# A graph network kernel: three gathered blocks on TensorE instead of four, mended rows by a product, and norms group by group

## The chip, the cores and the metric

The kernel runs on one core of a Trainium2 chip. The metric is the device time of one execution in microseconds; before the change it is 6759.45 us, the median of three runs (6757.0 to 6761.1). Engines: TensorE (PE), VectorE (DVE), ScalarE (ACT), GpSimd (POOL), and the queue of SyncE (SP), which only starts transfers.

## The reference

A graph of 6250 nodes with 64 channels and 200000 edges sorted by target. First three attention layers (GATv2, 4 heads of 16 channels), then one GIN layer with batch norm, each around a residual sum:

```python
h = relu(layernorm(x))
for each of 3 layers:
    xl, xr = h @ Wl, h @ Wr
    s = leaky_relu(xl[src] + xr[dst], 0.2)
    e = einsum('eho,ho->eh', s, a)
    alpha = softmax of e over the edges of one target
    h = segment_sum(xl[src] * alpha, dst) + b     # relu after layers 1 and 2
x = x + h
h = relu(layernorm(x))
msg = relu(h[src] + edge_attr @ W_edge.T + b_edge)
u = (h + segment_sum(msg, dst)) @ W1.T + b1
u = relu(gamma * (u - mean) * rsqrt(var + eps) + beta)
out = x + u @ W2.T + b2
```

## The kernel before

**Tiling.** The sorted edges are cut into 128 runs, one per partition, of J = 1568 edges. An edge loop walks all runs side by side in TURNS = 98 turns of G = 16 edges per partition, so a turn handles 16 blocks of 128 edges. There are four such loops, one per attention layer (l = 0, 1, 2) and one for the GIN layer. Nodes lie as 128 partitions x B = 49 blocks, taken in GROUPS = 7 groups of GB = 7 blocks.

**One turn.** For each block the 128 source rows (xl, 68 floats: 64 channels and 4 head sums) must come into the tile sb_xl. Two ways share the 16 blocks: POOL starts one indirect DMA per block for the first GD = 12 (`turn_gathers`, the helper's line is L489, table xl_table in memory), and PE fetches the last GE = 4. For a PE block it multiplies a one-hot matrix (which group of seven nodes a source is in) with the whole node table, kept in SBUF as two parts, 14 products of 476 columns (L577), then VectorE picks one of the seven rows in three steps of copy_predicated (L1066), and ScalarE copies it to sb_xl. SHARES splits the PE blocks into two halves q = 0 and 1 with their own semaphores. The one-hot matrices come from memory as bf16 and ScalarE widens them (`widen`); in layer 0 VectorE builds them from codes (L1059) and SP stores them for later loops. The other inputs of a turn are marks (the targets' xr rows, spread along the run by a scan, L1105).

VectorE's order in an attention turn is written by hand: s (L1126, waits for the gathers, for both PE halves and the xr scan), leaky relu times a (L1128), the head sums (L1130, L1131), the running maximum (L1133) and the exponents' arguments (L1135, L1136), the first pick, the multiply of the rows by their weights (L1157; its weights w_turn lie in PSUM, written by ScalarE at L767, and it frees sb_xl for the turn after the next), the other picks, and three scans of the running sums (L1108) for the next rows. ScalarE makes three exponentials (L767 w_turn, L752 the same values into v_in as denominators, L753 the decay factors in PSUM), copies into v_in and hands the running sums out (turn_out), which SP stores as state_rows. In a layer's last turn the multiply is L1141 and waits for all three exponentials. a_turn and w_turn lie in PSUM tile pB.

POOL may run ahead: sb_xl and the indices have two buffers, and a turn's gathers wait for the multiply of the turn two before (s_used).

**After a loop.** A node's result is the row of its last edge. Nodes whose run of edges crosses partitions must be mended: POOL gathers each partition's first run end (sb_local, one gather), `run_ends` combines it with the carries of earlier partitions (PE transposes, scans, exponentials) into sb_mend, POOL scatters sb_mend over the rows in memory, waits for it, and then gathers the 49 node blocks (sb_hot_f as node_rows). Per group VectorE divides, adds the bias and floors (L1245 to L1251), PE turns h and multiplies it by the next layer's weights (L588, L594), ScalarE copies XL and XR, SP stores both tables, and POOL scatters the marks (49 scatters, L493).

**After the third layer** the residual sum L1264, the layer norm (`layernorm`, L923 to L933) and the sum with b_edge (L1269) each run over all 49 blocks at once, SP stores the whole table in one transfer (L465), and VectorE cuts the table into its two parts (L1088 to L1090), adds b2 to x (L1273) and clears s_run. The GIN turn is shorter: picks, two scans, and the sum L1291 with the edge product (L631).

**The end.** After the GIN loop mending is the same with agg_rows (the sum L1310). L1314 adds each group to h, PE multiplies by W1 (L650), and only after all seven groups the mean is summed (L1323), the squares are taken around it (L900), the variance summed, the scale made, and seven groups go through relu (L906), W2 (L660, always into PSUM place pT) and the residual sum (L1343).

## Time and profile before

| | us |
|---|---|
| median of 3 runs | 6759.45 |
| the profiled execution | 6757.4 |
| its span, first to last instruction | 6755.6 |
| busy: PE, DVE, ACT, POOL | 5450.6, 4935.6, 4595.7, 4898.8 |

| stage | from - to, us |
|---|---|
| prologue | 0 - 236 |
| edge loop of layer 0 | 236 - 1764 |
| nodes, tables, marks | 1764 - 1922 |
| edge loop of layer 1 | 1922 - 3391 |
| nodes, tables, marks | 3391 - 3549 |
| edge loop of layer 2 | 3549 - 5018 |
| nodes, layer norm, table | 5018 - 5163 |
| GIN edge loop | 5163 - 6626 |
| nodes, batch norm, output | 6626 - 6756 |

A row of the timeline gives the start, the length, the engine, the line, the operation with out<-in, how many were merged (x28), and in brackets how long the engine was idle before it and what released it; "issue" is time in which it waited for nothing that the profile shows. A row of "tile" or "lines" sums many of a kind. Gathers of POOL are one row each, DMA_INDIRECT, with the time POOL took to start the transfer, not the transfer's own.

### The profile page before, as it was taken

Reading aid. Unit: us, or ns where it says so; the run is one execution under the profiler, and the core shown is the slowest. Engines: PE = TensorE matmul, PEld = TensorE weight load, DVE = VectorE, ACT = ScalarE, POOL = GpSimd, SP = SyncE. Lnnn points to the kernel's source line nnn. Section 1 sums busy time; section 2 is a strip of 40 time slices with the busy share of each in tenths; the row PEclk is TensorE's granted clock in tenths of the full one; section 3 lists DMA queues with packets and bytes.
Section 4 is the critical chain, followed back from the end, with each engine's and each line's share of the span. In section 5 each row is a group of like instructions: output and inputs, shape, how many; then the busy total and the mean of one; then the engine's idle time right before and its main releaser. Section 6 shows DMA issues by size and latency. Waiting matters only on the chain.

```text
span 6755.6 us, 91069 instructions
## 1 busy us (share of the span) xinstructions
PE 5450.6 (81%) x22976; PEld 4419.1 (65%) x22976; DVE 4935.6 (73%) x7082; ACT 4595.7 (68%) x6094; POOL 4898.8 (73%) x5111
## 2 busy tenths in 40 slices
PE   2588888888568888888829888888855999999995
PEld 1477777777457777777727777777744777777773
DVE  7599999999558888888828888888864344443332
ACT  1488787878458888888818888888853555555553
POOL 3777777777677777777767777777765777777774
PEclk9999999999689999999959999999977999999996
DMA  9566666666335555555524555555532444444441
GB/s 375 173 219 218 218 217 219 215 217 217 111 120 161 164 167 164 161 165 167 160 62 157 161 168 166 161 161 167 167 113 85 133 135 133 131 131 131 134 135 37
DMA packets 419937, 1096.29 MB, mean 162 GB/s; under 512 B 162528, under 2 KB 182640, under 8 KB 415558
## 3 DMA queue, kind: packets, MB, share of 16 engines
q1 hardware_dynamic: 241298, 863.33, 35.6%
q0 software_dynamic: 164208, 181.25, 12.7%
q10 hardware_dynamic: 14404, 51.46, 1.9%
q14 instruction: 23, 0.19, 0.0%
q8 instruction: 4, 0.07, 0.0%
HBM read 710.50 MB, written 385.09 MB: 162 GB/s over the span
## 4 chain that ended last, share of the span: by engine, by line
POOL 45%; issue 26%; DVE 16%; ACT 8%; DMA 2%; PE 2%; ACTq 1%; DVEq 1%; POOLq 0%; SPq 0%
POOL sb_xl L489 40%; DVE pG L1066 4%; ACT sb_turn_out L668 3%; DVE sb_s_run L1108 3%; POOL sb_hot_f L489 3%; ACT sb_hot L668 2%; POOL marks L493 2%; DVE sb_s L1291 2%; PE pG L577 1%; DMA sb_xl<-xl_table,sb_idx 1%; ACT sb_v_in L668 1%; DVE sb_e_in L1130 1%; DVE sb_lr L1128 1%; DVE sb_s L1126 1%; DVE sb_mark L1023 1%
## 5 line engine op out<-in xcount | busy, mean ns | idle before, releaser
L577 PE MATMUL pG<-sb_xl_parts,sb_hot 128*128 128x476 f32 x21952 | 5115.2, 391 | 1011.1 <-ACT sb_xl L668 577.7
L489 POOL DMA_INDIRECT sb_xl<-xl_table,sb_idx x4704 | 4501.2, 957 | 1484.0 <-issue 1466.4
L577 PEld LDWEIGHTS pG<-sb_xl_parts,sb_hot 128*128 128x128 f32 x21952 | 4220.6, 195 | 1945.9 <-issue 1332.2
L1066 DVE COPY_PREDICATED pG<-sb_pick_turn,pG 128x408 f32<-128x408 int32 (+2 forms) x2352 | 1017.2, 434 | 938.4 <-ACT sb_pick_turn L668 815.3
L668 ACT ACTIVATE sb_hot<-sb_wide 128x1792 fp32r<-128x1792 bf16 x784 | 1317.2, 1693 | 94.7 <-ACT sb_turn_out L668 73.9
L1108 DVE TENSOR_TENSOR_SCAN sb_s_run<-pB,sb_v_in 128x272 f32<-128x272 f32 (+2 forms) x1075 | 1083.4, 1016 | 24.5 <-ACT sb_turn_out L668 4.0
L668 ACT ACTIVATE sb_turn_out<-sb_s_run 128x1088 f32<-128x1088 f32 (+1 forms) x392 | 835.5, 2131 | 2.6 <-DVE sb_s_run L1108 2.6
L668 ACT ACTIVATE sb_xl<-pG 128x136 f32<-128x136 f32 (+2 forms) x826 | 242.4, 296 | 715.4 <-DVE pG L1066 623.4
L1105 DVE TENSOR_TENSOR_SCAN pB<-sb_same_c,pB 128x1024 f32<-128x1024 f32 x294 | 671.9, 2285 | 0.1
L668 ACT ACTIVATE sb_v_in<-sb_v_g 128x1024 f32<-128x1024 f32 x291 | 597.1, 2052 | 0.0
L668 ACT ACTIVATE pB<-sb_mark 128x960 f32<-128x960 f32 x294 | 553.4, 1882 | 13.6 <-DMA sb_mark<-marks 1.3
L1126 DVE TENSOR_TENSOR sb_s<-sb_xl,pB 128x1024 f32<-128x1024 f32 x294 | 358.2, 1218 | 216.5 <-DMA sb_xl<-xl_table,sb_idx 214.8
L668 ACT ACTIVATE sb_same_c<-sb_same 128x960 f32 (+1 forms) x294 | 305.3, 1038 | 248.5 <-issue 139.1
L1130 DVE TENSOR_REDUCE sb_e_in<-sb_lr 128x64 f32<-128x1024 f32 x294 | 359.1, 1221 | 10.0
L1128 DVE SCALAR_TENSOR_TENSOR sb_lr<-sb_s,pB 128x1024 f32<-128x1024 f32 x294 | 358.8, 1220 | 10.1
L1157 DVE TENSOR_TENSOR sb_v_g<-sb_xl,pB 128x1024 f32<-128x1024 f32 x291 | 355.1, 1220 | 10.1
L767 ACT ACTIVATE pB<-sb_wf_arg 128x64 f32<-128x64 f32 x294 | 67.0, 228 | 423.9 <-DVE sb_wf_arg L1136 416.9
L868 ACT ACTIVATE sb_v_in<-sb_s 128x1024 f32<-128x1024 f32 x98 | 199.1, 2032 | 14.6 <-DVE sb_s L1291 1.7
L668 ACT ACTIVATE pB<-sb_same 128x544 f32 (+1 forms) x98 | 62.5, 638 | 211.1 <-DVE sb_s_run L1108 211.1
L493 POOL DMA_INDIRECT marks<-sb_XR,sb_first_edge x147 | 146.1, 994 | 71.1 <-issue 71.1
L668 ACT ACTIVATE sb_v_in<-sb_s_run 128x68 f32<-128x68 f32 (+1 forms) x389 | 125.7, 323 | 98.5 <-DVE sb_s_run L1108 98.5
L753 ACT ACTIVATE pB<-sb_wf_arg 128x576 f32<-128x576 f32 x294 | 186.9, 636 | 0.0
(201 smaller groups left out, 2267.5 us busy)
## 6 DMA issues: line engine op xcount, KB each, us to landing
sb_wide<-hots SPq DMA_DIRECT2D x294, 896.0 KB
state_rows<-sb_turn_out SPq DMA_DIRECT2D x294, 576.0 KB
sb_mark<-marks SPq DMA_DIRECT2D x294, 512.0 KB
sb_wide<-codes SPq DMA_DIRECT2D x98, 896.0 KB
hots<-sb_wide SPq DMA_DIRECT2D x98, 896.0 KB, 3.7
sb_xl<-xl_table,sb_idx POOLq DMA_INDIRECT x4704
marks<-sb_hot_f SPq DMA_DIRECT2D x32, 1568.0 KB
agg_rows<-sb_turn_out ACTq DMA_DIRECT2D x98, 512.0 KB
```

What stands on the lines that cost most here:

```text
L489: return pool.indirect_dma_start(out=dst, out_offset=None, in_=table, in_offset=bass.IndirectOffsetOnAxis(ap=index, axis=0))
L493: return pool.indirect_dma_start(out=table, out_offset=bass.IndirectOffsetOnAxis(ap=index, axis=0), in_=src, in_offset=None)
L577: product = pe.matmul(pG[:, a, 0:GB * TW], hot[k][:, m, a * P:(a + 1) * P], xl_part[part][:, m * GB * TW:(m + 1) * GB * TW], start=(m == 0 ...
L668: return act.activation(out, in_, ACT.Copy)
L868: act.activation(v_lin[:, :, 1:G1], s[:].rearrange("p g c -> p c g"), ACT.Relu).then_inc(s_lin_relu, 1)
L1066: return dve.copy_predicated(rows[:, :, 0:n], over(pick_turn[:, k, stage, lo:hi], n), rows[:, :, at:at + n])
L1105: dve.tensor_tensor_scan(xr_flat, same_c[:].rearrange(flat3), xr_flat, 0.0, ALU.mult, ALU.add).then_inc(s_xr, 1)
L1108: return dve.tensor_tensor_scan(s_run[:, lo:hi, :].rearrange(flat3), factors[:, 0:(hi - lo) * G1], v_in[:, lo:hi, :].rearrange(flat3), 0.0 ...
L1126: tt(s[:], xl[:, k, :, 0:C], xr.rearrange("p c g -> p g c"), ALU.add).then_inc(s_added, 1)
L1128: done(dve.scalar_tensor_tensor(out=lr[:], in0=s[:], scalar=0.0, in1=blocks(a_turn, G), op0=ALU.max, op1=ALU.mult)); steps_done()
L1130: done(red(e_turn.rearrange("p h g -> p g h"), lr[:].rearrange("p g (h o) -> p g h o", h=H), AX.X, ALU.add)); steps_done()
L1157: tt(v_g[:].rearrange("p g (h o) -> p g h o", h=H), xl_heads, weights, ALU.mult).then_inc(s_used[k], 1)
```

## The change

- SHARES becomes ((0, 2), (2, 3)): GE = 3, GD = 13. PE's second half is one block, so a turn has 42 products instead of 56 and 13 gathers instead of 12; one-hot matrices are three quarters as wide.
- The weights of the multiply (L1157, L1141) are read from v_denom, a part of v_in in SBUF; w_turn and its exponential go. In a layer's last turn the multiply waits for the weights alone, the first half of the sums is handed out while the second is scanned.
- Mended rows are no longer scattered into memory. VectorE spreads sb_mend over the blocks (`spread`), one PE product per group places it on the partition of its node (`fix_rows`), and a copy_predicated puts it over the gathered node rows (`fix_group`). POOL goes from the local gather straight to the node gathers. Two maps for it are made in the prologue (ten short VectorE instructions and one product) and a constant lane_no is loaded.
- After the third layer residual sum, layer norm, table part and store are done per group (`input_group`); ScalarE takes the squares and the two casts; the bias b is added to x ahead of the groups, b2 after the first two GIN turns.
- At the end the batch norm sums follow the groups: the squares are taken around the mean of the first group and corrected; the output products alternate between pT and pP.

```diff
-SHARES = ((0, 2), (2, 4))
+SHARES = ((0, 2), (2, 3))
...
-        w_turn = pB[:, at:at + H * G].rearrange("p (h g) -> p h g", h=H)
-        a_turn = pB[:, at + H * G:at + H * G + C]
+        a_turn = pB[:, at:at + C]
         pE = pB[:, 0:1024]
+        pF = pB[:, 512:512 + GB * V].rearrange("p (b v) -> p b v", b=GB)
+        spread_mend = XL
...
+            sp.dma_start(lane_no[:, :], t["lane_no"].partition_broadcast(P)).then_inc(s_const, 16)
...
-            sp.wait_ge(s_gin, 2)
-            sp.dma_start(xl_table.rearrange("(p b) c -> p (b c)", p=P), XL.rearrange("p b c -> p (b c)")).then_inc(s_tab_l, 16)
+            for g in range(GROUPS):
+                sl = slice(g * GB, (g + 1) * GB)
+                sp.wait_ge(s_gin, g + 1)
+                sp.dma_start(xl_table.rearrange("(p b) c -> p b c", p=P)[:, sl, :], XL[:, sl, :]).then_inc(s_tab_l, 16)
...
                 gather(local[:, :], state_rows, run_row[:, 0:1]).then_inc(s_local, 16)
-                pool.wait_ge(s_mend, l + 1)
-                pool.sem_inc(s_passed, 1)
-                scatter(state_rows, mend_row[:, 0:1], mend[:, :]).then_inc(s_mended, 16)
-                pool.wait_ge(s_mended, (l + 1) * 16)
-                pool.sem_inc(s_passed, 1)
                 for g in range(GROUPS):
                     for b in range(g * GB, (g + 1) * GB):
...
+            def fix_rows(l, g, n=V):
+                if g < 2:
+                    pe.wait_ge(s_mend, l * 2 + (g + 1))
+                    pe.sem_inc(s_passed, 1)
+                if g:
+                    pe.wait_ge(s_fixed, l * GROUPS + g)
+                    pe.sem_inc(s_passed, 1)
+                pe.matmul(pF[:, :, 0:n], fix_part[:, :], spread_mend[:, g * GB:(g + 1) * GB, 0:n], start=True, stop=True).then_inc(s_fix, 1)
...
-                if g:
-                    pe.wait_ge(s_final, g)
+                if g >= 2:
+                    pe.wait_ge(s_final, g - 1)
                 for i in range(GB):
                     b = g * GB + i
...
+            def hand_out_first(first_done, k):
+                act.wait_ge(s_first_sums, first_done)
+                copy(turn_out[:, k, :, 0:HALF * H], s_run[:, 0:HALF * H, 1:G1].rearrange("p v g -> p g v"))
...
-                act.activation(v_denom, wf_arg[:, 0], ACT.Exp)
...
-                act.activation(w_turn, wf_arg[:, 0], ACT.Exp).then_inc(s_w, 1)
+                act.activation(v_denom, wf_arg[:, 0], ACT.Exp).then_inc(s_w, 1)
...
+            def low_part(g):
+                act.wait_ge(s_left, g + 1)
+                copy(xl_part[1][:, g * GB * TW:(g + 1) * GB * TW], left).then_inc(s_parts, 1)
+            for g in range(GROUPS):
+                sl = slice(g * GB, (g + 1) * GB)
+                act.wait_ge(s_centred, g + 1)
+                act.activation(h[:, sl, :], XL[:, sl, 0:C], ACT.Square).then_inc(s_centred_sq, 1)
+                if g:
+                    low_part(g - 1)
+                act.wait_ge(s_std, 2 * g + 3)
+                act.activation(stat[:, 2, sl], stat[:, 1, sl], ACT.Sqrt).then_inc(s_std, 1)
+                act.wait_ge(s_gin, g + 1)
+                copy(xl_part[0][:, g * GB * TW:(g + 1) * GB * TW], XL[:, sl, :].rearrange("p b c -> p (b c)")).then_inc(s_high, 1)
+            low_part(GROUPS - 1)
...
+            def squares(g):
+                act.wait_ge(s_mean, 1)
+                act.wait_ge(s_uc, g + 1)
+                sl = slice(g * GB * P, (g + 1) * GB * P)
+                act.activation(zT[:, sl], uT[:, sl], ACT.Square, bias=bn[:, 2:3]).then_inc(s_sq, 1)
...
-                weights = over(w_turn.rearrange("p h g -> p g h"), O)
+                weights = over(v_denom.rearrange("p h g -> p g h"), O)
                 if last:
-                    dve.wait_ge(s_v, turn_all + 1)
+                    dve.wait_ge(s_w, turn_all + 1)
+                    dve.wait_ge(s_v, turn_all)
                     tt(v_heads, xl_heads, weights, ALU.mult).then_inc(s_used[k], 1)
                     dve.wait_ge(s_used[k], use + 1)
                     dve.wait_ge(s_f, turn_all + 1)
+                    dve.wait_ge(s_v, turn_all + 1)
                     dve.wait_ge(s_out, turn_all)
-                    scan_sums(f_flat, 0, HALF * H)
+                    scan_sums(f_flat, 0, HALF * H).then_inc(s_first_sums, 1)
...
+            def spread(lo, hi, n=V):
+                sl = slice(lo * GB, hi * GB)
+                tt(spread_mend[:, sl, 0:n], mend[:, 0:n].unsqueeze(1).to_broadcast([P, (hi - lo) * GB, n]),
+                   over(fix_block[:, sl], n), ALU.mult).then_inc(s_mend, 1)
+            def fix_group(l, g, n=V):
+                sl = slice(g * GB, (g + 1) * GB)
+                dve.wait_ge(s_nrow[g], (l + 1) * (16 * GB))
+                dve.sem_inc(s_passed, 1)
+                dve.wait_ge(s_fix, l * GROUPS + (g + 1))
+                dve.sem_inc(s_passed, 1)
+                dve.copy_predicated(node_rows[:, sl, 0:n], over(fix_mask[:, sl].bitcast(I32), n), pF[:, :, 0:n]).then_inc(s_fixed, 1)
+                dve.wait_ge(s_fixed, l * GROUPS + (g + 1))
...
+            done(tt(x[:], x[:], blocks(b_all[:, (LAYERS - 1) * C:LAYERS * C], B), ALU.add))
+            dve.memset(s_run[:], 0.0)
+            def left_part(g):
+                dve.wait_ge(s_high, g + 1)
+                dve.wait_ge(s_parts, LAYERS * GROUPS + g)
+                src = XL[:, g * GB:(g + 1) * GB, :].rearrange("p b c -> p (b c)")
+                tt(left, src, xl_part[0][:, g * GB * TW:(g + 1) * GB * TW].bitcast(F32), ALU.subtract).then_inc(s_left, 1)
+            def input_group(g):
+                sl = slice(g * GB, (g + 1) * GB)
+                fix_group(LAYERS - 1, g)
+                done(ts(recip[:, sl, :], node_rows[:, sl, C:V], 1e-16, None, ALU.add)); last()
+                done(dve.reciprocal(recip[:, sl, :], recip[:, sl, :])); last()
+                done(tt(h[:, sl, :].rearrange("p b (h o) -> p b o h", h=H),
+                        node_rows[:, sl, 0:C].rearrange("p b (o h) -> p b o h", h=H),
+                        recip[:, sl, :].unsqueeze(2).to_broadcast([P, GB, O, H]), ALU.mult)); last()
+                done(tt(x[:, sl, :], x[:, sl, :], h[:, sl, :], ALU.add)); last()
+                done(red(stat[:, 0, sl], x[:, sl, :], AX.X, ALU.add)); last()
+                done(ts(stat[:, 0, sl], stat[:, 0, sl], 1.0 / C, None, ALU.mult)); last()
+                centred = XL[:, sl, 0:C]
+                tt(centred, x[:, sl, :], over(stat[:, 0, sl], C), ALU.subtract).then_inc(s_centred, 1)
+                dve.memset(XL[:, sl, C:TW], 0.0)
+                if g:
+                    left_part(g - 1)
+                dve.wait_ge(s_centred, g + 1)
+                dve.wait_ge(s_centred_sq, g + 1)
+                done(red(stat[:, 1, sl], h[:, sl, :], AX.X, ALU.add)); last()
+                ts(stat[:, 1, sl], stat[:, 1, sl], 1.0 / C, EPS, ALU.mult, ALU.add).then_inc(s_std, 1)
+                dve.wait_ge(s_std, 2 * g + 4)
+                done(dve.reciprocal(stat[:, 3, sl], stat[:, 2, sl])); last()
+                done(dve.scalar_tensor_tensor(out=h[:, sl, :], in0=centred, scalar=0.0, in1=over(stat[:, 3, sl], C),
+                                              op0=ALU.max, op1=ALU.mult)); last()
+                tt(centred, h[:, sl, :], blocks(be_all[:, :], GB), ALU.add).then_inc(s_gin, 1)
...
+            done(tt(x[:], x[:], blocks(b2_all[:, :], B), ALU.add)); last()
...
+            spread(0, 1, C)
+            spread(1, GROUPS, C)
...
+                fix_group(LAYERS, g, C)
                 tt(h[:, sl, :], h[:, sl, :], node_rows[:, sl, 0:C], ALU.add).then_inc(s_z, 1)
-            u3 = uT.rearrange("c (b q) -> c b q", b=B)
-            z3 = zT.rearrange("c (b q) -> c b q", b=B)
-            def node_sum(v3, ready):
-                for g in range(GROUPS):
-                    dve.wait_ge(ready, g + 1)
-                    done(red(group_sum[:, g:g + 1], v3[:, g * GB:(g + 1) * GB, 0:P - 1], AX.XY, ALU.add))
-                done(red(group_sum[:, GROUPS:], v3[:, 0:LAST_PAD, P - 1], AX.X, ALU.add)); last()
-                done(red(bn[:, 0:1], group_sum[:, :], AX.X, ALU.add)); last()
-            dve.wait_ge(s_weights, 16 * 9)
-            node_sum(u3, s_uc)
-            ts(bn[:, 2:3], bn[:, 0:1], -1.0 / N, None, ALU.mult).then_inc(s_mean, 1)
-            dve.wait_ge(s_mean, 1)
-            node_sum(z3, s_sq)
-            ts(bn[:, 4:5], bn[:, 0:1], 1.0 / N, EPS, ALU.mult, ALU.add).then_inc(s_bnstd, 1)
+                if g:
+                    group_total(group_sum, u3, s_uc, g - 1)
+                if g == 1:
+                    last()
+                    ts(bn[:, 2:3], group_sum[:, 0:1], -1.0 / (GB * (P - 1)), None, ALU.mult).then_inc(s_mean, 1)
+                if g >= 2:
+                    group_total(group_sq, z3, s_sq, g - 2)
+            last_lane(group_sum, u3, s_uc)
+            last_lane(group_sq, z3, s_sq)
+            group_total(group_sq, z3, s_sq, GROUPS - 2)
+            group_total(group_sum, u3, s_uc, GROUPS - 1); last()
```

## Rows read from the trace of the kernel before

**Rows 1.** Windows: us, busy (count) of PE, PEld, DVE, ACT, POOL; clock, DMA, GB/s.

```profile
1922.00:3391.00 1469.00, 1279.32 (x5460) 1055.02 (x5459) 1313.28 (x1859) 1205.37 (x1652) 1101.39 (x1164) 0.95 0.51 162
5163.00:6626.00 1463.00, 1373.87 (x5768) 1070.40 (x5766) 591.40 (x870) 848.89 (x867) 1087.19 (x1153) 1.00 0.43 131
```

**Rows 2.** Timeline, one layer-1 turn: start us, us, instruction, [idle before it, releaser].

```profile
2507.63 0.94 POOL L489 DMA_INDIRECT sb_xl<-xl_table,sb_idx  x1 [0.30 <-issue]
...
2510.08 1.22 DVE L1126 TENSOR_TENSOR sb_s<-sb_xl,pB 128x1024 f32<-128x1024 f32 x1 [0.81 <-DMA sb_xl<-xl_table,sb_idx]
...
2515.74 1.22 DVE L1157 TENSOR_TENSOR sb_v_g<-sb_xl,pB 128x1024 f32<-128x1024 f32 x1
2516.36 0.94 POOL L489 DMA_INDIRECT sb_xl<-xl_table,sb_idx  x1 [0.30 <-issue]
...
2518.62 6.29 PE L577 MATMUL pG<-sb_xl_parts,sb_hot 128*128 128x476 f32 x28 [0.67 <-ACT sb_xl L668]
...
2525.00 1.22 DVE L1126 TENSOR_TENSOR sb_s<-sb_xl,pB 128x1024 f32<-128x1024 f32 x1 [0.80 <-DMA sb_xl<-xl_table,sb_idx]
```

**Rows 3.** Tile sb_xl on POOL, layers 0, 1, GIN: ns minimum/median/maximum, first, last start.

```profile
L489 POOL DMA_INDIRECT sb_xl<-xl_table,sb_idx x1176: 940/944/1859, 229.1 to 1751.8; - x196
L489 POOL DMA_INDIRECT sb_xl<-xl_table,sb_idx x1176: 940/944/1060, 1906.9 to 3378.1; - x196
L489 POOL DMA_INDIRECT sb_xl<-xl_table,sb_idx x1176: 938/944/3032, 5130.7 to 6608.5; - x196
```

**Rows 4.** Timeline: last turn and mending of layer 0; mending of layer 2; GIN's.

```profile
1760.29 1.97 DVE L1141 TENSOR_TENSOR sb_v_in<-sb_xl,pB 128x1024 f32<-128x1024 f32 x1 [1.05 <-ACTq L771]
...
1771.37 0.94 POOL L489 DMA_INDIRECT sb_local<-state_rows,sb_run_row  x1 [18.64 <-DMA state_rows<-sb_turn_out]
...
1781.26 0.97 POOL L489 DMA_INDIRECT sb_hot_f<-state_rows,sb_last_edge  x1 [2.05 <-DMA state_rows<-sb_mend,sb_mend_row]
...
5024.74 0.94 POOL L489 DMA_INDIRECT sb_local<-state_rows,sb_run_row  x1 [18.95 <-DMA state_rows<-sb_turn_out]
...
5032.90 0.97 POOL L489 DMA_INDIRECT sb_hot_f<-state_rows,sb_last_edge  x1 [2.05 <-DMA state_rows<-sb_mend,sb_mend_row]
...
6621.19 1.19 DVE L1291 TENSOR_TENSOR sb_s<-sb_xl,pB 128x1024 f32<-128x1024 f32 x1
...
6634.35 0.94 POOL L489 DMA_INDIRECT sb_local<-agg_rows,sb_run_row  x1 [24.95 <-DMA agg_rows<-sb_turn_out]
...
6639.76 0.97 POOL L489 DMA_INDIRECT sb_hot_f<-agg_rows,sb_last_edge  x1 [1.44 <-DMA agg_rows<-sb_mend,sb_mend_row]
```

**Rows 5.** Timeline: PE's first products of layer 0, after a long rest.

```profile
236.19 8.62 PE L577 MATMUL pG<-sb_xl_parts,sb_hot 128*128 128x476 f32 x28 [146.07 <-ACT sb_hot L668]
```

**Rows 6.** Timeline: gathers that a VectorE instruction runs into.

```profile
1018.93 1.65 POOL L489 DMA_INDIRECT sb_xl<-xl_table,sb_idx  x1 [0.30 <-issue]
...
1019.32 1.15 DVE L1059 TENSOR_SCALAR sb_wide<-sb_wide,sb_code_no 128x3584 bf16<-128x3584 int16 x1
...
5133.82 3.42 DVE L1273 TENSOR_TENSOR sb_x<-sb_x,sb_b_all 128x3136 f32<-128x3136 f32 x1
...
5135.03 3.03 POOL L489 DMA_INDIRECT sb_xl<-xl_table,sb_idx  x1 [0.30 <-issue]
...
6649.70 0.62 DVE L1314 TENSOR_TENSOR sb_h<-sb_h,sb_hot_f 128x448 f32<-128x448 f32 x1 [12.65 <-DMA sb_hot_f<-agg_rows,sb_last_edge]
6649.76 1.38 POOL L489 DMA_INDIRECT sb_hot_f<-agg_rows,sb_last_edge  x1 [0.30 <-issue]
```

**Rows 7.** Timeline: third layer's last node gather and the table store.

```profile
5093.01 0.94 POOL L489 DMA_INDIRECT sb_hot_f<-state_rows,sb_last_edge  x1 [0.30 <-issue]
...
5123.68 0.33 SPq L465 DMA_DIRECT2D xl_table<-sb_hot_f  x1
```

**Rows 8.** Lines grouped, 6704 to 6756: busy, mean ns, idle before and releaser.

```profile
L900 ACT ACTIVATE sb_wide<-sb_wide,sb_bn 64x896 f32<-64x896 f32 x7 | 6.6, 1030 | 1.6 <-DVE sb_bn L1329 1.6
L1343 DVE TENSOR_TENSOR sb_XR<-pG,sb_x 128x256 f32<-128x256 f32 (+1 forms) x14 | 4.8, 385 | 24.9 <-PE pG L660 24.9
```

154 lines of the change are left out of this document (93 added, 61 removed).

## The prediction

> **What bounds the kernel now.** Start with the busy shares by stage. In layer 1's loop no engine looks full: PE is busy 1279 of 1469 us, DVE 1313, ACT 1205, POOL only 1101 [rows 1]. So look next at one turn. DVE starts a turn with the sum at L1126, at 2510.08 and again at 2525.00, 14.9 us apart, and both times it sat idle for 0.8 us until a transfer into sb_xl landed [rows 2]. That transfer is a row gather of POOL. A gather lasts 0.94 us and 0.30 us of "issue" stand ahead of each [rows 2], so the busy share hides a quarter of POOL's time. The starts show it: 1176 gathers from 1906.9 to 3378.1 are one each (3378.1 - 1906.9) / 1175 = 1.252 us [rows 3], and 12 of them are 15.02 us, the whole turn. POOL's stream bounds this layer, and the third, which repeats it. Layer 0 spaces them by (1751.8 - 229.1) / 1175 = 1.296 us and the GIN loop by (6608.5 - 5130.7) / 1175 = 1.258. In the GIN loop PE is nearly as full, 1374 of 1463 us at clock 1.00 [rows 1], and lags at the end: the last gather starts at 6608.5, its turn's sum L1291 only at 6621.19 [rows 3, 4], 12.7 us later; in layer 1 the sum follows the gather by 2.45 us (2507.63 to 2510.08) [rows 2].
>
> **The 13th gather.** The change gives POOL, which bounds, a thirteenth gather in each of 98 turns of four loops, and takes 14 products from PE, which waits. A gather more is 1.252 us, so layers 0, 1 and 2 pay 98 x 1.252 = 122.7 us each, 368 in all. The GIN loop after is 1273 x 1.252 = 1593.8 plus some 2.7 for one gather held up by x + b2, which stays in the loop's first turns, against 1477.8 now: +118.7. There PE falls to 42 of 56 products and is ahead at the end, so the 12.7 us of lag shrink to 2.5: -10.2. **Sum 477.**
> What PE, DVE and ACT save per turn (14 products of 6.29 / 28 = 0.22 us, a smaller widening copy, one exponential, smaller selections) I cost at nothing: the stream of gathers covers it. If the stream were not the bound, this would be the gain. PE will rest longer, some 6 us a turn. After a long rest 28 products took 8.62 us, not 6.29 [rows 2, 5]; 8.62 + 14 x 0.22 = 11.8 us still fit into 16.3, so nothing is added.
>
> **The new operand of the multiply at L1157.** The weights moved from PSUM (w_turn) to SBUF (v_denom, part of v_in). So this multiply now reads two tiles of SBUF. Today a gather that starts in its middle is not touched: L1157 runs 2515.74 to 2516.96, the gather of 2516.36 lasts 0.94 [rows 2]. But L1314 and L1273, tensor_tensor with two inputs in SBUF, do hold a gather. L1314 ends at 6650.32 and the gather begun at 6649.76 lasts 1.38; L1273 ends at 5137.24 and the one begun at 5135.03 lasts 3.03 [rows 6]. Both end 0.82 us after the VectorE instruction: the delay is the instruction's end, less the gather's start, less 0.12. Where would it fall in a turn? Everything is tied to the turn's last gather, T = 2507.63. L1157 runs from T + 8.11 to T + 9.33; the seventh gather after T starts at T + 8.73 (2516.36). With the formula it is held 9.33 - 8.73 - 0.12 = 0.48 us, and since DVE starts by T and POOL by itself, the meeting repeats every turn. VectorE's start wavers by hundredths, and I take 0.45. Layers 1 and 2: 98 x 0.45 = 44 us each. In layer 0 the one-hot of L1059 holds a gather already (1.65 us at 1018.93, [rows 6]); that multiply is a little later against its T, I take 0.60, 59 us, and leave L1059's own hold (0.5 a turn: its 1522.7 us from first to last gather are 51.5 more than layer 1's) as it is, since its instruction gets shorter (2688 for 3584 columns) while the gather moves further into it. **Sum 147.** The bounds: nothing (as now, [rows 2]), and, if the strided second read made the multiply as slow as a 2 us one, 0.8 more a turn; I go by L1314 and L1273, the same kind of instruction beside the same kind of gather.
> The Trainium skill has a rule here that speaks for less: "SBUF — State Buffer", section "Who interferes with whom", says that a VectorE instruction with two SBUF inputs contends only with GpSimd instructions that read SBUF, and infers that generating descriptors needs the write side, so that tensor_tensor does not hold a gather. By that rule this term would be 0; the 1.38 and 3.03 us above disagree with the inference.
>
> **Mended rows.** Now the local gather, the mend, its scatter and the wait for its landing stand before the first node gather: 1771.37 to 1781.26 = 9.9 us, 5024.74 to 5032.90 = 8.2 (layer 1 the same), 6634.35 to 6639.76 = 5.4 [rows 4]. After it the node gathers follow the local one by 1.25: -8.6, -6.9, -6.9, -4.2 = -26.6. New on DVE is the spreading of the mended row over the blocks, 2856 elements at the speed of L1273 (3.42 for 3136, [rows 6]) = 3.1 us, two inputs in SBUF. It meets the gather stream: on average 3.1 - 0.6 - 0.1 = 2.4 us, four times: +9.6. The fix product and the copy per group (448 to 476 columns, about 0.7) are hidden behind 7 gathers, 8.8 us, per group, apart from the last group at the two ends below; between layers the marks' scatters follow the node gathers on POOL and cover it. Last turn of a layer: L1141 no longer waits for three exponentials (idle 1.05, [rows 4]) and half of the hand-out goes beside the second scan: about -2.1, three times, -6.3. **Sum -23.3.**
>
> **Third layer to GIN loop.** From the last node gather, 5093.01, to the first GIN gather, 5130.7, are 37.7 us, of which layer norm on all 49 blocks and the table's store (5123.68 to 5130.7) are the most [rows 3, 7]. After: landing 2.4 as in [rows 2], then one group's chain, some 14 short DVE and ACT instructions of 0.2 to 0.9 us (0.62 for 448 elements as at L1314, [rows 6]), estimated 8.5, then a store a seventh as large, estimated 2.5: 13.4, so -24.3. Against it: x + b of 3.4 us now beside the node gathers, +2.7, and some five two-input instructions per group in the stream, 0.6 a group over six groups, +3.6. DVE's work per group, about 8.3 us, just fits into 8.8; should it not, each missing 0.3 costs 2 us in all. **Sum -18.**
>
> **End.** The squares of seven groups (6.6 us and 1.6 idle, [rows 8]) mostly move ahead of the last group: -6.8, and +0.7 for the last group's fix. The seven output groups alternate between PSUM places, so L1343 (2 x 0.385 and the hand-over, about 0.85, [rows 8]) is hidden for six of them: 6 x 0.85 = -5.1. **Sum -11.2.** The prologue's additions stand behind the ranks' round trip through memory and cost nothing; without that cover they are ten short instructions, 2 us.
>
> **Total:** 477 + 147 - 23 - 18 - 11 = +572 us. The profiled execution took 6757.4 (span 6755.6); 7329 for it, and with the median 2.05 above it (6759.45), 7331. No change means within 0.2%, 13.5 us, about what a measurement tells here.
>
> **Rivals.**
> *The multiply holds nothing.* All two-input holds fall away (147 + 9.6 + 2.7 + 3.6 = 163): 7168. For it: gathers beside L1157 run free today [rows 2], and L1314 and L1273 are not of its shape. Against it: what holds there is two inputs in SBUF, and that is what it gets [rows 6]. Chance 0.20. It is the case that the Trainium skill's inference above leads to.
> *The multiply also becomes longer.* With its second operand strided by 17 elements it could take as long as L1141 with a strided output, 1.97 [rows 4]: 0.75 more hold in 294 turns, +220: 7551. Against it: reads from sb_xl are strided already and run at 1.22. Chance 0.05.
> *PE stays at 1.2 GHz in the GIN loop,* because it rests more: 0.22 doubled is 0.45, times 42 = 18.9 us a turn, and the edge products (1374 us in some 96.6 turns are 14.2, less 12.6, [rows 1], doubled) 3.2 more, 22 in all, above POOL's 16.3: 98 x 5.7 = +560, 7890. Against it: 28 products after 146 us of rest lost only 2.3 us in all [rows 5]. Chance 0.02.
> *Faster.* The 0.30 us ahead of each gather is a wait for something else, and with fewer products the thirteen gathers squeeze into today's 15 us. It decides at a spacing of 15.02 / 13 = 1.155. Then, with no holds either, only the moved parts and the lag count: -23 - 18 - 11 - 10 = -62, 6697. Against it: the median gather is 944 ns in layer 0, layer 1 and the GIN loop, under quite different loads of DVE and DMA [rows 1, 3]. Chance 0.01.
> The rest, 0.72, is the forecast with its own range 7260 to 7400: 0.3 to 0.6 us of hold and 25 us either way for the ends. The range to give takes in the first rival too: 7145 to 7400. Chances: faster 0.01, same 0.01, slower 0.98.
>
> **What would show it.** Gathers spaced 1.25 us with 13 a turn, L1126's successor still idle for a transfer into sb_xl, one gather of about 1.4 us per attention turn right beside the multiply and none in the GIN loop; layer 1's loop about 1639 us from first to last gather (1595 if nothing is held), the GIN loop 1597; the GIN sum 2.5 us after the last gather; 13 us between the last node gather and the GIN gathers. Wrong would be: a turn whose sum waits for ACT or PE instead, or a spacing other than 1.25 with nothing beside it.

## The result and the profile after

| | us |
|---|---|
| before, median of 8 runs | 6758.0 |
| after, median of 8 runs | 7300.95 |
| the profiled execution's span after | 7301.4 |

The changed kernel is slower by 8.0%: the ratio is 1.0802, with a 95% interval from 1.0791 to 1.0814. The forecast was 7331, in a range of 7145 to 7400.

The lines that answer to [rows 1], the windows of the layer-1 loop and of the GIN loop after the change (same columns; they start and end with the gathers here):

```profile
2070.00:3702.00 1632.00, 1132.27 (x4116) 917.62 (x4116) 1265.28 (x1852) 1121.52 (x1558) 1244.44 (x1273) 0.81 0.44 135
5585.00:7177.00 1592.00, 1235.42 (x4508) 937.87 (x4508) 571.31 (x880) 777.19 (x879) 1204.34 (x1273) 0.90 0.37 109
```

PE, DVE and ACT all do less work in more time. POOL does more: 13 gathers a turn instead of 12. The chain that ended last, by engine, says the same:

```profile
POOL 67%; issue 26%; DMA 3%; DVE 3%; PE 1%; POOLq 0%; ACT 0%; SPq 0%; DVEq 0%; ACTq 0%
```

Tile sb_xl on POOL in layers 0, 1, 2 and the GIN loop, the answer to [rows 3], with the kernel's new line numbers:

```profile
L501 POOL DMA_INDIRECT sb_xl<-xl_table,sb_idx x1274: 940/945/1549, 230.5 to 1920.4; - x182
...
L501 POOL DMA_INDIRECT sb_xl<-xl_table,sb_idx x1274: 940/945/1573, 2070.0 to 3702.5; - x182
...
L501 POOL DMA_INDIRECT sb_xl<-xl_table,sb_idx x1274: 940/945/1729, 3852.3 to 5484.0; - x182
...
L501 POOL DMA_INDIRECT sb_xl<-xl_table,sb_idx x1274: 940/945/3183, 5584.9 to 7177.5; - x182
```

The spacing in the GIN loop is (7177.5 - 5584.9) / 1273 = 1.251 us. In layers 1 and 2 it is 1.282, in layer 0 1.3275. So something beside the thirteenth gather lengthens the attention loops, and not the GIN loop. One turn of layer 1, timeline (the answer to [rows 2]):

```profile
2801.82 0.95 POOL L501 DMA_INDIRECT sb_xl<-xl_table,sb_idx  x1 [0.30 <-issue]
...
2804.32 1.22 DVE L1181 TENSOR_TENSOR sb_s<-sb_xl,pB 128x1024 f32<-128x1024 f32 x1 [3.23 <-DMA sb_xl<-xl_table,sb_idx]
...
2809.31 0.94 POOL L501 DMA_INDIRECT sb_xl<-xl_table,sb_idx  x1 [0.30 <-issue]
...
2809.94 1.23 DVE L1214 TENSOR_TENSOR sb_v_g<-sb_xl,sb_v_in 128x1024 f32<-128x1024 f32 x1
...
2810.56 1.42 POOL L501 DMA_INDIRECT sb_xl<-xl_table,sb_idx  x1 [0.30 <-issue]
```

DVE now idles 3.23 us ahead of the turn's sum, for a transfer into sb_xl: POOL bounds the turn by a wide margin. The multiply starts 8.12 us after the turn's last gather (2801.82), as before. The gather that begins inside it, 8.74 after, lasts 1.42 us. By the formula of the prediction (the instruction's end, less the gather's start, less 0.12) it is held 2811.17 - 2810.56 - 0.12 = 0.49 us. The gather of 2809.31, already under way when the multiply begins, is not touched.

The first and last gathers of each tile answer cut the whole span into nine parts. This table is worked out from them, for every kernel of the study that bears on the gathers (us; "to" is the stretch between two loops):

```
                  start   L0    to L1   L1    to L2   L2    to GIN  GIN    end
before            229.1 1522.7 155.1 1471.2 154.6 1472.1 125.9 1477.8 147.1
after             230.5 1689.9 149.6 1632.5 149.8 1631.7 100.9 1592.6 123.9
three blocks      229.1 1629.3 154.2 1590.3 154.4 1590.3 126.3 1592.0 136.5
weights in SBUF   229.1 1584.6 155.8 1518.5 154.4 1519.9 126.3 1473.7 146.2
after, four bl.   229.8 1583.5 149.9 1513.8 149.8 1517.1 100.0 1473.1 134.0
after, PSUM       229.1 1630.4 149.8 1591.8 149.8 1591.1 101.2 1591.9 124.0
after, PSUM+four  229.9 1523.9 149.9 1476.3 149.9 1474.0 101.9 1475.9 133.8
```

From before to after the loops grew by 167.2, 161.3, 159.6 and 114.8 us, 602.9 in all, and the rest shrank by 57.1.

### The profile page after: what moved, and what is told of

It reads as the page before. It is cut to its first block, busy times and chain, and to the rows that moved or that the text cites. A ratio compares the mean times of both kernels' runs of the same rounds, so it can differ in the third digit from the quotient of the medians.

```text
span 7301.4 us, 80163 instructions
## 1 busy us (share of the span) xinstructions
PE 4849.3 (66%) x17546; PEld 3827.0 (52%) x17546; DVE 4792.8 (66%) x7157; ACT 4251.6 (58%) x5830; POOL 5412.9 (74%) x5499
## 4 chain that ended last, share of the span: by engine, by line
POOL 67%; issue 26%; DMA 3%; DVE 3%; PE 1%; POOLq 0%; ACT 0%; SPq 0%; DVEq 0%; ACTq 0%
POOL sb_xl L501 63%; POOL sb_hot_f L501 2%; POOL marks L505 2%; DMA sb_xl<-xl_table,sb_idx 2%; DVE sb_mark L1067 1%; DVE sb_s L1394 0%; DMA sb_idx<-src_edges 0%; POOLq L532 0%; PE pG L673 0%; PE pG L683 0%; DMA ranks<-sb_ranks_i 0%; PE pG L667 0%; PE pB L594 0%; ACT sb_turn_out L691 0%; DMA state_rows<-sb_turn_out 0%
## 5 line engine op out<-in xcount | busy, mean ns | idle before, releaser
L501 POOL DMA_INDIRECT sb_xl<-xl_table,sb_idx x5096 | 4998.9, 981 | 1565.0 <-issue 1556.4
L581 PE MATMUL pG<-sb_xl_parts,sb_hot 128*128 128x476 f32 x16464 | 4461.4, 434 | 2054.0 <-ACT sb_xl L691 1799.5
L581 PEld LDWEIGHTS pG<-sb_xl_parts,sb_hot 128*128 128x128 f32 x16464 | 3614.7, 224 | 2942.3 <-issue 2386.1
L1121 DVE COPY_PREDICATED pG<-sb_pick_turn,pG 128x136 f32<-128x136 int32 (+4 forms) x2352 | 850.8, 364 | 844.4 <-ACT sb_pick_turn L691 735.8
L691 ACT ACTIVATE sb_hot<-sb_wide 128x1792 fp32r<-128x1792 bf16 (+1 forms) x784 | 1021.1, 1315 | 72.6 <-ACT sb_turn_out L691 49.5
L1181 DVE TENSOR_TENSOR sb_s<-sb_xl,pB 128x1024 f32<-128x1024 f32 x294 | 359.0, 1221 | 890.1 <-DMA sb_xl<-xl_table,sb_idx 889.1
L691 ACT ACTIVATE sb_turn_out<-sb_s_run 128x1088 f32<-128x1088 f32 (+3 forms) x395 | 832.1, 2107 | 10.5 <-DVE sb_s_run L1163 10.3
L691 ACT ACTIVATE sb_xl<-pG 128x136 f32<-128x136 f32 (+3 forms) x826 | 221.0, 270 | 805.5 <-DVE pG L1121 693.4
L1214 DVE TENSOR_TENSOR sb_v_g<-sb_xl,sb_v_in 128x1024 f32<-128x1024 f32 x291 | 356.3, 1224 | 10.1
L1394 DVE TENSOR_TENSOR sb_s<-sb_xl,pB 128x1024 f32<-128x1024 f32 x98 | 119.6, 1221 | 219.9 <-DMA sb_xl<-xl_table,sb_idx 219.9
L501 POOL DMA_INDIRECT sb_hot_f<-state_rows,sb_last_edge x147 | 157.3, 1070 | 44.8 <-issue 44.8
```

What stands on the lines that cost most here:

```text
L501: return pool.indirect_dma_start(out=dst, out_offset=None, in_=table, in_offset=bass.IndirectOffsetOnAxis(ap=index, axis=0))
L581: product = pe.matmul(pG[:, a, 0:GB * TW], hot[k][:, m, a * P:(a + 1) * P], xl_part[part][:, m * GB * TW:(m + 1) * GB * TW], start=(m == 0 ...
L691: return act.activation(out, in_, ACT.Copy)
L1121: return dve.copy_predicated(rows[:, :, 0:n], over(pick_turn[:, k, stage, lo:hi], n), rows[:, :, at:at + n])
L1181: tt(s[:], xl[:, k, :, 0:C], xr.rearrange("p c g -> p g c"), ALU.add).then_inc(s_added, 1)
L1214: tt(v_g[:].rearrange("p g (h o) -> p g h o", h=H), xl_heads, weights, ALU.mult).then_inc(s_used[k], 1)
```

## The experiments

**First four: the two costs apart.** "Three blocks" and "weights in SBUF" are the kernel before with one part of the change each; the other two are the changed kernel with one part taken back. The edit of a_four and b_three is one line, SHARES:

```
 a_four:   -SHARES = ((0, 2), (2, 3))   +SHARES = ((0, 2), (2, 4))
 b_three:  -SHARES = ((0, 2), (2, 4))   +SHARES = ((0, 2), (2, 3))
```

a_psum, on the changed kernel (b_sbuf is the reverse on the kernel before):

```
-        a_turn = pB[:, at:at + C]
+        w_turn = pB[:, at:at + H * G].rearrange("p (h g) -> p h g", h=H)
+        a_turn = pB[:, at + H * G:at + H * G + C]
...
-                act.activation(v_denom, wf_arg[:, 0], ACT.Exp).then_inc(s_w, 1)
+                act.activation(v_denom if last else w_turn, wf_arg[:, 0], ACT.Exp).then_inc(s_w, 1)
...
                     act.wait_ge(s_used[k], use + 1)
+                    act.activation(v_denom, wf_arg[:, 0], ACT.Exp)
...
-                weights = over(v_denom.rearrange("p h g -> p g h"), O)
+                weights = over((v_denom if last else w_turn).rearrange("p h g -> p g h"), O)
```

What was expected of b_three, b_sbuf, a_psum and a_four:

> The kernel before with TensorE fetching three blocks and POOL thirteen, nothing else of the change. Theory (each added gather costs its 1.25 us and no more): 6758 + 482 = 7240 us (7225 to 7255), 15.04 + 1.25 = 16.3 us a turn in layer 1. Rival A (the thirteenth gather costs more than its own time): 6758 + 603 = 7361 us. Rival C (POOL had slack for it): 6758 us.

> The kernel before with the weights of the multiply out of SBUF and one exponential of ScalarE less a turn; nothing else of the change. Theory (held gathers): 6758 + 121 = 6879 us (6850 to 6905), all of it in the three attention loops, none in the GIN loop. By the prediction's 0.45 and 0.60 us a turn it would be 6758 + 147 = 6905 us. Rival A (holds nothing): 6758 us.

> The changed kernel with the multiply's weights written to PSUM again in all turns but the last of a layer, and a second exponential of 0.23 us on ScalarE; thirteen gathers stay. Theory (held gathers): the 121 us of the three attention loops above 98 x 1.249 us go, 7301 - 121 = 7180 us (7160 to 7200), and no gather of layer 1 that begins within the multiply lasts 1.4 us. Rival A (the operand in SBUF holds nothing): 7301 us.

> The changed kernel with TensorE fetching four blocks of a turn and POOL twelve, as before; all else of the change stays. Theory (two separate costs: 392 more gathers at 1.25 us, and a gather held while VectorE's multiply reads its weights out of SBUF): the four loops grew by 602.9 us from the kernel before to the changed one, of which 3 x 122.4 + 114.8 = 482 us are the added gathers and 121 us the held ones. This kernel should lose the 482 us alone: 7301 - 482 = 6819 us (6800 to 6840), slower than before by 0.9%, with gathers of 1.25 to 1.45 us still beside the multiply in layer 1. Rival A (the excess over 1.25 us a gather belongs to the thirteenth gather, the operand in SBUF holds nothing): 7301 - 603 = 6698 us, faster than before by 0.9%. Rival B (the tails gain only with three blocks on TensorE): above 6840 us.

Measured: b_three 7204.9 us (ratio 1.0661, 1.0643 to 1.0679), b_sbuf 6910.4 (1.0225, 1.0208 to 1.0242), a_psum 7160.4 (1.0594, 1.0576 to 1.0612), a_four 6857.4 (1.0148, 1.0132 to 1.0165). The kernel before beside them took 6758.7.

Neither part alone explains the loss, and together they do. The thirteenth gather alone costs 7204.9 - 6758.7 = 446 us. The weights in SBUF alone cost 152, and taking them back gives 7301.0 - 7160.4 = 141. Rival A, in which the operand in SBUF holds nothing, is out in three kernels. Taking the weights back to PSUM also gives ScalarE its second exponential again, but that has no part in it. POOL was busy with the gathers of the four loops for 1302.6, 1245.1, 1244.8 and 1205.6 us in the changed kernel, and for 1243.4, 1204.8, 1204.0 and 1204.9 in a_psum. The differences, 59.2, 40.3, 40.8 and 0.7, are what the loops themselves differ by: 59.5, 40.7, 40.6 and 0.7. So all of it is gathers that last longer. Rival C, in which POOL had slack for the thirteenth gather, is out by 446 us. Tile sb_xl on POOL in layer 1, first of a_psum and then of b_three, shows no gather above 1.06 us:

```profile
L502 POOL DMA_INDIRECT sb_xl<-xl_table,sb_idx x1274: 940/944/1057, 2009.3 to 3601.1; - x182
```

```profile
L489 POOL DMA_INDIRECT sb_xl<-xl_table,sb_idx x1274: 940/944/1045, 2012.6 to 3602.9; - x182
```

In b_sbuf a gather that begins in the multiply lasts longer, by as much as is left of the multiply: up to 1.57 us in layer 1. All else is the kernel before, less one exponential. Timeline of b_sbuf:

```profile
3000.43 1.23 DVE L1156 TENSOR_TENSOR sb_v_g<-sb_xl,sb_v_in 128x1024 f32<-128x1024 f32 x1
...
3001.00 1.47 POOL L489 DMA_INDIRECT sb_xl<-xl_table,sb_idx  x1 [0.30 <-issue]
```

By the formula: 3001.66 - 3001.00 - 0.12 = 0.54, and 1.47 - 0.94 = 0.53.

All four sizes expected were off, by 20 to 38 us. b_three came 35 us under its 7240, because the added gathers cost less than 1.25 us each (below, where the prediction is gone through). a_psum came 20 us under its 7180 for the same reason: the expectation had charged 482 of the loops' 603 us to the gathers, and in b_three's loops they cost 458, so more of the rest was hold. b_sbuf and a_four came 31 and 38 us over their 6879 and 6819. That put a_four above the 6840 us that rival B had named, but rival B (what was saved behind the loops needs three blocks) is not the cause: the stretches between the loops are 149.9, 149.8 and 100.0 us, as in the changed kernel. The surplus is in the loops. With twelve gathers a turn the operand in SBUF costs 61.9, 47.3 and 47.8 us in the three loops (157), with thirteen 59.5, 40.7 and 40.6 (141). How much of an instruction a gather meets depends on where in the turn both stand, and the expectation had carried the number of one schedule over to another.

**The multiply in halves.** Is the price that of an exclusive hold, or of shared bandwidth? The edit, on the changed kernel:

```
-                    tt(v_g[:].rearrange("p g (h o) -> p g h o", h=H), xl_heads, weights, ALU.mult).then_inc(s_used[k], 1)
+                    v_g_heads = v_g[:].rearrange("p g (h o) -> p g h o", h=H)
+                    tt(v_g_heads[:, 0:G // 2], xl_heads[:, 0:G // 2], weights[:, 0:G // 2], ALU.mult)
+                    tt(v_g_heads[:, G // 2:G], xl_heads[:, G // 2:G], weights[:, G // 2:G], ALU.mult).then_inc(s_used[k], 1)
```

> The changed kernel with the multiply of a turn (128x1024, 1.23 us, both operands in SBUF) cut into two instructions over 8 blocks each; nothing else. Theory (a gather that begins within such an instruction is held to its end, so the price goes with the square of its length): about half of the 141 us of the attention loops goes, 7301 - 65 = 7236 us (7215 to 7260), and the held gathers of layer 1 last up to 1.1 or 1.2 us where they lasted up to 1.57. Rival (gather and multiply share SBUF's bandwidth, the price goes with the bytes): 7301 us, gathers as long as before. Second rival (two more instructions on VectorE are on the path): above 7310 us.

Measured: 7203.7 us (1.0656, 1.064 to 1.0672), 97 us less for the same bytes (its runs lie between 7199.9 and 7223.1). Shared bandwidth is out, and a hold that ends with the instruction stays. The saving was larger than the 65 expected: added up over the rows, the multiply's holds fell from 118 us to 38. The longest gathers of layer 1 still last 1.45 us, not 1.2. By the formula a half of 0.69 us can hold a gather for up to 0.57, so the 1.2 was set too low. Timeline of one turn of layer 1 of a_halves:

```profile
2404.09 0.69 DVE L1215 TENSOR_TENSOR sb_v_g<-sb_xl,sb_v_in 128x512 f32<-128x512 f32 x1
...
2404.67 0.95 POOL L501 DMA_INDIRECT sb_xl<-xl_table,sb_idx  x1 [0.30 <-issue]
2404.70 0.69 DVE L1216 TENSOR_TENSOR sb_v_g<-sb_xl,sb_v_in 128x512 f32<-128x512 f32 x1
...
2420.80 0.69 DVE L1216 TENSOR_TENSOR sb_v_g<-sb_xl,sb_v_in 128x512 f32<-128x512 f32 x1
...
2421.01 1.30 POOL L501 DMA_INDIRECT sb_xl<-xl_table,sb_idx  x1 [0.30 <-issue]
```

The first gather begins 0.03 us ahead of the second half and 0.11 before the end of the first: 0.95 us, nothing lost, although the second half runs beside it for its whole 0.69 us. In the next turn the gather begins inside the second half: 2421.49 - 2421.01 - 0.12 = 0.36 us held. I read this so: the first gather got its turn where one half ends and the other begins, and what it had got it kept.

**The spread in seven, and the fixing product earlier.** One long two-input instruction per layer end, and one order of products at the end. The edit, on the changed kernel (the wait of fix_rows counts every group's spread):

```
-                spread(0, 1)
-                spread(1, GROUPS)
+                for g in range(GROUPS):
+                    spread(g, g + 1)
...
-                fix_rows(LAYERS, g, C)
+                if g == 0:
+                    fix_rows(LAYERS, g, C)
...
                 product.then_inc(s_zT, 1)
+                if g + 1 < GROUPS:
+                    fix_rows(LAYERS, g + 1, C)
```

> The changed kernel with the spread of the mended row made in seven instructions, one for each group of nodes (the large one was 3.70 us), and at the end with each group's fixing product issued ahead of the group's W1 product. Theory: the gather held for 2.65 us behind each layer loop is held for 0.5 us at most, so the stretches between the loops fall from 149.6 to some 147.5 us (twice) and from 100.9 to some 99; at the end the groups follow each other by 8.8 instead of 9.30 us, with 2 us of hold gone too: 123.9 to some 119. Sum 7301 - 11 = 7290 us (7283 to 7298). Rival (the held gather is made up for by what follows it): the stretches keep their lengths, 7301 us.

Measured: 7301.7 us (1.0800, 1.0783 to 1.0816), no different from the changed kernel. Inside the profile both edits did what was expected. The stretches between the loops went from 149.6 to 147.7, from 149.8 to 147.8 and from 100.9 to 100.2, and the end from 123.9 to 119.1, 9.4 us in all. But its four loops together are 11.2 us longer, with the same instructions in them: the median gather of this profile takes 947 ns, not 945. Over 5096 gathers that is 10 us. An effect of 0.13% is below what a kernel of some 5100 serial gathers lets one measure in its time. It can be read in its stretches. Node gathers at the end of layer 0, timeline, first of the changed kernel and then of a_spread7:

```profile
1941.79 3.70 DVE L1272 TENSOR_TENSOR sb_hot_f<-sb_mend,sb_fix_block 128x476 f32<-128x476 f32 x2
...
1942.71 3.59 POOL L501 DMA_INDIRECT sb_hot_f<-state_rows,sb_last_edge  x1 [0.30 <-issue]
```

```profile
1943.16 4.04 DVE L1274 TENSOR_TENSOR sb_hot_f<-sb_mend,sb_fix_block 128x476 f32<-128x476 f32 x7
...
1943.98 1.21 POOL L501 DMA_INDIRECT sb_hot_f<-state_rows,sb_last_edge  x1 [0.30 <-issue]
1945.50 1.39 POOL L501 DMA_INDIRECT sb_hot_f<-state_rows,sb_last_edge  x1 [0.30 <-issue]
```

One gather held for 2.65 us became two held for 0.27 and 0.45, though VectorE needs longer in all. The sum expected, 7290 us, was missed all the same.

**Both costs taken back.** a_four_psum has the two edits of a_four and a_psum; best adds those of a_spread7.

> The changed kernel with both of its prices taken back: four blocks on TensorE and twelve on POOL, and the multiply's weights in PSUM in all turns but a layer's last; the mended rows by a product, the third layer's groups and the batch norm stay. Theory (the costs add): the four blocks with weights in SBUF took 6857 us, and the weights in SBUF cost the kernel before 152 us, so 6857 - 152 = 6705 us (6692 to 6718), 0.8% faster than before; the three attention loops as before (1522, 1471 and 1472 us), the stretches between the loops 149.8 instead of 155 us, 101 instead of 126, and 134 instead of 147 at the end. Rival (what was saved behind the loops depends on the other two edits): 6758 us.

> Four blocks on TensorE, weights in PSUM, and the seven spreads with the earlier fixing product at the end: all that gained, nothing that cost. Theory: 6705 - 11 = 6694 us (6680 to 6710), 0.95% faster than before. Rival (with twelve gathers a turn the end is bound by the linear sums, so the product's place brings nothing): 6700 us or more.

Measured: a_four_psum 6710.8 us (ratio 0.9927, 0.9914 to 0.9941), best 6701.2 (0.9914, 0.9901 to 0.9928). The costs add up to within 6 and 7 us of what was expected, and the parts of the change that concern the node groups are a gain once the rest is gone. The rival for the end, that with twelve gathers a turn the product's place brings nothing, did not come true: the end went from 133.8 to 129.0 us.

**The one-hot build in pieces.** Layer 0's loop stays 48 to 51 us above layer 1's in every kernel with four blocks and the weights in PSUM. The one thing that layer 0 has more is the build. The edit, on best, for n = 2 and n = 4:

```
-                ts(staged[k].rearrange("p m e -> p (m e)"), staged_code[k], code_no[:, 0:1], None, ALU.is_equal).then_inc(s_hot[k], 1)
+                for c in range(n):
+                    part = slice(c * HOT // n, (c + 1) * HOT // n)
+                    ins = ts(staged[k].rearrange("p m e -> p (m e)")[:, part], staged_code[k][:, part], code_no[:, 0:1], None, ALU.is_equal)
+                ins.then_inc(s_hot[k], 1)
```

> The best kernel so far (four blocks on TensorE, weights in PSUM, seven spreads, early fixing product; 6701 us, layer 0's loop 1524.4 us against 1473.2 in layer 1) with layer 0's one-hot build (128x3584, 1.14 us, once a turn) cut into two instructions of some 0.6 us. Theory (layer 0's 51 us above layer 1 are gathers held by this build, as the one of 1.64 us that began at 1005.69 and ended 0.12 us after the build; with three blocks on TensorE the build was 0.91 us long and layer 0 lost 39 us): the gather is let go between the halves, and a third to a half of the 51 us goes: 6701 - 22 = 6679 us (6670 to 6690). Rival D (a gather under way when the first half begins stays held until both are done): 6701 us. Rival E (layer 0 is bound by VectorE's own turn of 14.98 us): 6701 us or more, with POOL idle on the multiply.

> The same with the build cut into four instructions of some 0.35 us. Theory: as two halves or somewhat better in what is held, but VectorE's turn in layer 0 grows by some 0.2 us to 15.2, above POOL's 14.98 us of gathers, so no better than with two: 6679 us (6665 to 6700). Rival D: 6701 us.

Measured: best_oh2 6657.4 us (0.9853, 0.9836 to 0.9869), best_oh4 6679.3 (0.9885, 0.9869 to 0.9902). The build's hold was the 51 us. With halves layer 0's loop takes 1475.9 us, with quarters 1499.0, in best 1524.4. Rivals D and E are out. The theory had the cause, and its "a third to a half" was too little: the halves took nearly all. Timeline of best and then of best_oh2, layer 0:

```profile
1005.69 1.64 POOL L502 DMA_INDIRECT sb_xl<-xl_table,sb_idx  x1 [0.30 <-issue]
...
1006.07 1.14 DVE L1118 TENSOR_SCALAR sb_wide<-sb_wide,sb_code_no 128x3584 bf16<-128x3584 int16 x1
```

```profile
1013.24 0.94 POOL L502 DMA_INDIRECT sb_xl<-xl_table,sb_idx  x1 [0.35 <-issue]
...
1013.30 1.33 DVE L1120 TENSOR_SCALAR sb_wide<-sb_wide,sb_code_no 128x1792 bf16<-128x1792 int16 x2
```

In best the gather is under way for 0.38 us when the build begins, and it ends 0.12 us after the build all the same. So this instruction also holds a gather that is under way, which the multiply does not. The gather beside the two halves keeps its 0.94 us, and the same end plus 0.12 explains the first half. That half is over at 1013.98 (0.68 us), so the gather could end from 1014.10 on, and by itself it ends at 1014.18. The second half begins 0.7 us into the gather; in best no build that begins 0.77 us or more into a gather holds it either. Why so late an instruction no longer holds was not found out.

That four pieces are worse than two is what the expectation feared: VectorE now sets the turn. In best, layer 0, the waits of DVE's sum for gathers are 53.2 us in 28 turns; in best_oh2 and best_oh4 that wait has no row at all. In best_oh4 the sums follow each other by 15.28 us with no idle time ahead of them (timeline), in best_oh2 by 15.05 on average:

```profile
1002.97 1.20 DVE L1188 TENSOR_TENSOR sb_s<-sb_xl,pB 128x1024 f32<-128x1024 f32 x1
...
1018.25 1.22 DVE L1188 TENSOR_TENSOR sb_s<-sb_xl,pB 128x1024 f32<-128x1024 f32 x1
```

The build takes 1.14 us in one piece, 1.33 in two and 1.54 in four, and VectorE's turn (from one sum to the next where the sum does not wait) grows with it, from 14.91 to 15.04 and 15.28 us. POOL's twelve gathers need 14.98. So layer 0 with twelve gathers is where VectorE and POOL are equally full, and a further gain there must shorten both.

best_oh2 beats both kernels, by 1.5% the one before and by 8.8% the changed one (6657.4 / 7301.0 = 0.912).

## Why the prediction was right

The sign, the size and the place were right: POOL's stream stays the bound, a thirteenth gather goes into it, and the multiply holds one gather a turn. Not every term was: 7331 was 30 us over, and one match in layer 0 is luck. Term by term, with the parts measured one by one:

| term | predicted | measured | from |
|---|---|---|---|
| thirteenth gather, L0 | +122.7 | +106.6 | three blocks less before |
| the same, L1, L2 | +122.7 each | +119.1, +118.2 | the same |
| the same, GIN loop | +118.7 | +114.2 | the same |
| lag at the GIN loop's end | -10.2 | -10.6 | the same |
| operand in SBUF, L0, L1, L2 | +59, +44, +44 | +59.5, +40.7, +40.6 | after less a_psum |
| stretch L0 to L1 | -8.3 | -4.6 | after less three blocks |
| stretch L1 to L2 | -6.6 | -4.6 | the same |
| stretch L2 to GIN | -24.6 | -25.4 | the same |
| end, without the lag | -13.0 | -12.6 | the same |

The stretches' predictions are the sums of its terms for mended rows, last turn, third layer and end.

**Layer 0.** The table puts the miss of layer 0 on the thirteenth gather, 106.6 for 122.7, and has the operand in SBUF right, 59.5 for 59. The gathers themselves say otherwise. This table adds up by how much each gather of layer 0 outlasts the median one, sorted by the VectorE instruction beside it (us; number of gathers held):

| layer 0 | beside the one-hot build | beside the multiply |
|---|---|---|
| before | 50.6 (96) | none |
| three blocks | 39.0 (96) | none |
| after, PSUM | 40.0 (96) | none |
| after | 56.6 (96) | 40.3 (97) |
| weights in SBUF | 77.8 (96) | 35.2 (82) |

The prediction left the build's hold at half a microsecond a turn, since the instruction gets shorter while the gather moves further into it. In the changed kernel that came out within 6 us. What it had too high is the multiply's hold in layer 0: it took 0.60 us a turn, and it is 0.41, as in layer 1 (38.8 us in 98 turns). The 59.5 us match the +59 by luck: 40 are the multiply's, and 17 of the rest are the build's, whose hold is 56.6 us instead of a_psum's 40.0 because its place in the turn moved. In the changed kernel a gather begins inside the build; in a_psum it is under way when the build begins. Timeline, layer 0, of the changed kernel and then of a_psum:

```profile
1014.46 1.23 DVE L1214 TENSOR_TENSOR sb_v_g<-sb_xl,sb_v_in 128x1024 f32<-128x1024 f32 x1
1015.25 1.25 POOL L501 DMA_INDIRECT sb_xl<-xl_table,sb_idx  x1 [0.30 <-issue]
...
1016.61 0.91 DVE L1114 TENSOR_SCALAR sb_wide<-sb_wide,sb_code_no 128x2688 bf16<-128x2688 int16 x1
...
1016.80 1.54 POOL L501 DMA_INDIRECT sb_xl<-xl_table,sb_idx  x1 [0.30 <-issue]
```

```profile
1004.26 1.42 POOL L502 DMA_INDIRECT sb_xl<-xl_table,sb_idx  x1 [0.30 <-issue]
...
1004.65 0.91 DVE L1116 TENSOR_SCALAR sb_wide<-sb_wide,sb_code_no 128x2688 bf16<-128x2688 int16 x1
```

So a price found by adding or taking away one part also holds what that part moves. The 141 and 152 us are right as what the operand costs these kernels, but only 118 of the 141 are held by the multiply.

**The thirteenth gather** was sized too high, with 477 by the prediction and 446 in b_three's time. Of the 31 us, layer 0 has 16: three blocks alone make the build shorter (1.15 to 0.91 us), and its hold goes from 50.6 to 39.0 us. In the other loops POOL had not been quite without a wait before. What POOL idled before its gathers is in the tile's own account. Of the kernel before and then of b_three, GIN loop:

```profile
L489 POOL DMA_INDIRECT sb_xl<-xl_table,sb_idx x1176: 938/944/3032, 5130.7 to 6608.5; - x196
its engine sat idle before it (us, times) until:
  issue: 400.2, 1167
  DVEq L1293: 2.7, 9
```

```profile
L489 POOL DMA_INDIRECT sb_xl<-xl_table,sb_idx x1274: 940/944/3030, 5473.9 to 7065.9; - x182
its engine sat idle before it (us, times) until:
  issue: 420.7, 1261
  DVEq L1293: 4.0, 13
```

The first gather's own wait is in both (36.73 and 36.80 us). Without it the kernel before idled 366.2 us in 1175 gathers and b_three 387.9 in 1273. In the latter that is 0.3047 a gather, so the former holds 366.2 - 1175 x 0.3047 = 8.2 us over that steady gap. In the rows they stand ahead of one gather a turn from 5898 us on: 0.42 to 0.55 us instead of 0.30. I take them for waits; the rows name no releaser. The thirteenth gather swallowed these: 98 x 1.249 - 8.2 = 114.2, what was measured. The attention loops have 1 to 2 us of the same each, and layers 1 and 2 had 2 us of short holds that went too. A stream that is the bound "always" still waits now and then, and what is added to it first fills these waits.

**The operand in SBUF** is the term in which the prediction went against the Trainium skill. The loops lost 141 us to it for 147 predicted, with the luck of layer 0 in it; layers 1 and 2 paid 40.7 and 40.6 for 44 each. The Trainium skill's page "SBUF — State Buffer", section "Who interferes with whom", infers that a tensor_tensor does not hold descriptor generation, since it takes only the read side of the shared port pair. The 1.42 and 1.47 us gathers and the 141 to 157 us of three kernels disagree with that inference. The Trainium skill's rule in the same section, that two SBUF inputs contend with a GpSimd instruction that reads SBUF, agrees with them, if it is the reading of the row numbers (sb_idx) at a gather's start that waits. That would be why a gather under way at 2809.31 went on while the next was held. This is argued from when the holds begin, not shown: no kernel here gave the row numbers in another way. Nor was the rival that the multiply gets longer any part of it: 1.23 us for 1.22.

**The mended rows** gave less between the layers: 4.6 us where 8.3 and 6.6 were expected. The local gather and the node gathers do follow each other by 1.25 us as predicted (1937.70 and 1938.94), and the last turn gave its 2.3 us (1937.70 - 1920.43 = 17.3, before 1771.37 - 1751.8 = 19.6). From the first node gather to layer 1's first gather it takes 2070.0 - 1938.94 = 131.1 us for 1906.9 - 1781.26 = 125.6 [rows 3, 4]. Of these 5.4 us, 2.65 are the gather held by the spread (2.4 predicted). The rest is in six gathers and scatters of the node groups, one a group, that now last 1.34 to 1.46 us (the scatters 1.34 for 1.0 or less). One of them, timeline:

```profile
1976.80 0.91 DVE L1323 TENSOR_TENSOR sb_h<-sb_hot_f,sb_recip 128x448 f32<-128x448 f32 x1
```

The row of the gather beside it reads:

```profile
1976.99 1.42 POOL L501 DMA_INDIRECT sb_hot_f<-state_rows,sb_last_edge  x1 [0.30 <-issue]
```

This gather is held 0.48 us, where the formula would give 0.60, so the formula is not exact for every instruction. These instructions are old. But the fixing copy ahead of them moved them within the group, and now they meet gathers that they had missed. The prediction had costed the fix at nothing, as hidden behind the gathers; it is hidden, but it shifts what stands behind it.

**Third layer to GIN loop.** 13.4 us from the last node gather to the first GIN gather were predicted, 5584.90 - 5571.47 = 13.43 measured.

```profile
5571.47 0.95 POOL L501 DMA_INDIRECT sb_hot_f<-state_rows,sb_last_edge  x1 [0.31 <-issue]
...
5584.90 0.94 POOL L501 DMA_INDIRECT sb_xl<-xl_table,sb_idx  x1 [12.48 <-issue]
```

**The end** came as forecast in its sum, with a small wait that the prediction did not name. At the end of the kernel the groups follow each other by 9.30 us, more than their seven gathers' 8.8, because the fixing product stands behind the W1 product on PE. Timeline, two of the seven copies, of the changed kernel and then of a_spread7:

```profile
7234.97 0.65 DVE L1282 COPY_PREDICATED sb_hot_f<-sb_fix_mask,pB 128x448 f32<-128x448 int32 x1 [6.03 <-PE pB L594]
7244.27 0.65 DVE L1282 COPY_PREDICATED sb_hot_f<-sb_fix_mask,pB 128x448 f32<-128x448 int32 x1 [6.03 <-PE pB L594]
```

```profile
7236.43 0.65 DVE L1284 COPY_PREDICATED sb_hot_f<-sb_fix_mask,pB 128x448 f32<-128x448 int32 x1 [5.56 <-DMA sb_hot_f<-agg_rows,sb_last_edge]
7245.28 0.65 DVE L1284 COPY_PREDICATED sb_hot_f<-sb_fix_mask,pB 128x448 f32<-128x448 int32 x1 [5.58 <-DMA sb_hot_f<-agg_rows,sb_last_edge]
```

Issued ahead of it, the copy waits for the gathers again, and the groups are 8.85 us apart.

**The other rivals.** PE did not become the bound of the GIN loop. Its mean granted clock did fall, from 1.00 to 0.90 there and from 0.95 to 0.81 in layer 1, but it is busy 1235 us of 1592, and the turn's sum comes 2.66 us after the last gather (7177.52 to 7180.18), 12.7 before. And the 0.30 us ahead of each gather are no wait that shrinks under pressure: they were 388.2 us in 1274 gathers, 0.305 each, in each of the three attention loops after the change.

## What to carry to other kernels

Look for the engine whose instructions have the same small "issue" gap ahead of each of them: its stream may be the bound at a busy share of 75%, and work taken off a fuller engine and given to it is paid in full, less only the few waits that it still had. Before an operand moves from PSUM to SBUF, see what POOL does beside that VectorE instruction: a second SBUF input cost 141 to 152 us here, a third of what the thirteenth gather cost, to save one exponential of 0.23 us. To say what holds what, add up the lengths of the held instructions themselves; the difference of two kernels' times mixes a hold with what else has moved. Where a long VectorE instruction holds another engine's stream, cutting it in two can cost 0.1 to 0.2 us and give back most of the hold.

## What the runs showed of the hardware that was not expected

Two kinds of VectorE instruction hold a gather in two ways. The tensor_tensor with two SBUF inputs holds only a gather that begins within it (by 0.2 to 0.65 us in the attention loops, 2.65 at a layer's end), and such a gather ends 0.82 us after it. The one-hot build, a tensor_scalar from int16 to bf16, holds those too, and also one that is under way (1.64 us for 0.94), which ends 0.12 us after it. The holds repeat at nearly the same places turn after turn, so cutting an instruction in two took away 97 of 141 us and 48 of 51 us, more than half, and a hold beside one instruction moved a gather into another. And the same gather took a median of 944 or 945 ns in some profiled executions and 947 in others, which alone moves this kernel by 10 to 15 us.
